# Output projection, second norm and router of an attention and expert kernel in blocks of 128 tokens

### What does this kernel compute?

```python
x = x + attention(layernorm(x), ctx)      # B, S, D = 32, 112, 512; 16 heads; 375 keys of 128
# attention: q (b,s,h,:) against rotated keys, softmax over 375 keys,
#   ctx_c = einsum('bhsl,bld->bhsd', attn, kv_rope)
#   out   = (ctx_c by w_kc_kv, per head) @ Wo.T    -> per head a folded 128 x 512 matrix
x = x + experts(layernorm(x))             # 64 experts, top 8 of them for each token
# logits = x @ router_w.T ; weights = the 8 largest of softmax(logits), divided by their sum
# tokens are numbered over (position, batch); an expert takes its first 64 tokens in that order
```

### What does the change do?

Columns of a unit are ordered (token, head), so that a unit is 32 tokens with all 16 heads. Four units make a block of 128 tokens, over batch borders. The context is written to `[128, head, 128 tokens]`, the output projection takes a whole block for each head, and residual, norm, logits and routing work on 28 blocks of 128 rows. The running count per batch, which was a VectorE sum of masks, becomes one or two small matmuls (`count`) that shift and cut the masks of a block, a VectorE sum from PSUM and a GpSimd copy. The queries are read with a stride. The list of steps is unrolled for all 112 units. One pair of experts instead of two is loaded ahead of the loop's end.

```diff
-NU = GB * H * S // UC
+UT = UC // H
+NU = B * S // UT
+TB = B * S // P
+UB = P // UT
...
-        summed, normed, routed = batch_at(3), batch_at(4), batch_at(5)
-        heads = heads_of(t - 3) if has(t - 3) else []
+        summed, normed, routed, ended = (block_at(lag) for lag in (9, 10, 11, 12))
+        k, quarter = divmod(t - 6, UB)
         for j in range(BLK):
             if t < NU:
                 s += [("scores", (t, j)), ("exp", (t, j))]
+            if j == 0:
+                if routed is not None:
+                    s.append(("logits", routed))
+                if ended is not None:
+                    s += [("count", b) for b in range(B) if (S * b + S - 1) // P == ended]
...
-            s += [("out", (t - 3, *heads[k])) for k in range(j * len(heads) // BLK, (j + 1) * len(heads) // BLK)]
             if j == 2 and normed is not None:
                 s.append(("ln2b", normed))
-            if j == 1 and routed is not None:
-                s.append(("logits", routed))
-            if j == 2 and has(t - 2):
+            if 0 <= k < TB:
+                s.append(("out", (k, quarter * BLK + j)))
+            if j == 2 and 0 <= t - 2 < NU:
                 s.append(("ctx", t - 2))
+            if j == 2 and routed is not None:
+                s.append(("route", routed))
             if j == 3 and t < NU:
                 s += [("rinv", t), ("norm", t)]
-        if routed is not None:
-            s.append(("route", routed))
...
-            elif kind in ("fa", "fo", "logits"):
+            elif kind in ("fa", "fo", "logits", "count"):
                 put((kind, n, 0), s_bank())
...
-        EARLY = 2
+        EARLY = 1
...
-                    for _, at, c, w in halves(n):
-                        last = nc.scalar.copy(ctxTh[:, c:c + w], banks[bank][:, at:at + w])
-                    last.then_inc(ctx_upper, 1)
+                    nc.scalar.copy(ctx_place(ctxTh, n), banks[bank][:, :].rearrange("p (q h) -> p q h", h=H)
+                                   ).then_inc(ctx_upper, 1)
...
-                    last = split(banks[OUT][0:S, :], [(ctxTh[:, c], ctxTl[:, c], w_oh[:, h, :], w_ol[:, h, :])],
-                                 h == 0, h == H - 1)
+                    last = split(banks[OUT][:, :], [(ctxTh[k % 2][:, h, :], ctxTl[k % 2][:, h, :], w_oh[:, h, :],
+                                                     w_ol[:, h, :])], h == 0, h == H - 1)
...
+                elif kind == "count":
+                    k, o = divmod(S * n, P)
+                    pe.wait_ge(moves_made, 2)
+                    pe.wait_ge(rt_step, RS * ((S * n + S - 1) // P) + 5)
+                    bank, m = plan.use(region, 0, kind, n)
+                    pe.wait_ge(free[bank], m)
+                    both = o + S > P
+                    last = nc.tensor.matmul(banks[bank][0:S, 0:E], moves[:, P + o:P + o + S], mask[k % 2][:, :],
+                                            start=True, stop=not both)
+                    if both:
+                        last = nc.tensor.matmul(banks[bank][0:S, 0:E], moves[:, o:o + S], mask[(k + 1) % 2][:, :],
+                                                start=False, stop=True)
+                    last.then_inc(ready[bank], 1)
```

More of the change, by code:

```diff
@@ L47, with pieces, first_unit, last_unit @@
 AHEAD = ("kvtr", "kvsplit", "qsplit")
-BELOW = 39500
+BELOW = 43200
 NS, NT, T0, ACC, OUT = 3, 3, 3, 6, 7
[L53 to L77, removed]
-    s = []
[L81 to L92, removed]
-        summed, normed, routed = batch_at(3), batch_at(4), batch_at(5)
-        heads = heads_of(t - 3) if has(t - 3) else []
-        if keys_at(2) is not None:
-            s.append(("rope", keys_at(2)))
+def pieces(n):
+    b, q = divmod(UT * n, S)
+    if q + UT <= S:
+        return [(b, 0, q, UT)]
+    return [(b, 0, q, S - q), (b + 1, S - q, 0, UT - S + q)]
+def first_unit(b):
+    return b * S // UT
+def last_unit(b):
+    return ((b + 1) * S - 1) // UT
+def loop_steps():
+    s = []
+    for t in range(NU + 9):
+        def block_at(lag):
+            k, r = divmod(t - lag, UB)
+            return k if r == 0 and 0 <= k < TB else None
+        keys = [i for i in range(1, B) if first_unit(i) - 2 == t]
+        summed, normed, routed, ended = (block_at(lag) for lag in (9, 10, 11, 12))
+        k, quarter = divmod(t - 6, UB)
+        s += [("rope", i) for i in keys]
         for j in range(BLK):
@@ L181, in put @@
             count[bank] += 1
-        loop = name in ("head", "body", "last")
+        loop = name == "loop"
         def s_bank():
@@ L210, in region @@
                 put((kind, n, 0), ACC)
-            elif kind == "out" and n[2] == 0:
-                put((kind, n[1], 0), OUT)
+            elif kind == "out" and n[1] == 0:
+                put((kind, n[0], 0), OUT)
             elif kind == "bank":
@@ L245, in attention_then_experts @@
     plan.region("plast", project_steps(False, True), 1)
-    plan.region("head", body_steps(True, False), 1)
-    plan.region("body", body_steps(False, False), NG - 2)
-    plan.region("last", body_steps(False, True), 1)
+    plan.region("loop", loop_steps(), 1)
     NQR = 4
@@ L254, in attention_then_experts @@
                 + [("bank", (1 + E // NPL, OUT))], 1)
-    outs_before = plan.before("head", 0, OUT)
+    outs_before = plan.before("loop", 0, OUT)
     UP, HTR, GTR, DOWN = 0, 2, 4, 6
@@ L306, in attention_then_experts @@
         kvTh1, kvTl1 = am("kvTh1", [P, LE], F32R), am("kvTl1", [P, LE], F32R)
[L307 to L310, removed]
+        qpf = [am(f"qpf{i}", [P, H, S]) for i in range(2)]
+        n2w = am("n2w", [P, ROW])
         negmax = am("negmax", [P, 2, BLK])
@@ L317, in attention_then_experts @@
         rs1 = am("rs1", [S, 2])
[L318 to L328, removed]
+        st2 = am("st2", [P, 6])
+        mv2 = am("mv2", [P, 2, 2])
+        ve2 = am("ve2", [P, 1])
+        rs2 = am("rs2", [P, 2])
+        negm = am("negm", [P, 1])
+        e8 = am("e8", [P, 8])
+        se = am("se", [P, 1])
+        rse = am("rse", [P, 1])
+        mask = [am(f"mask{i}", [P, E], BF16) for i in range(2)]
         run = am("run", [S, E])
@@ L370, in attention_then_experts @@
         kvTh, kvTl = [kvTh0, kvTh1], [kvTl0, kvTl1]
-        qpTh = [sm(f"qpTh{i}", [P, UC], F32R) for i in range(2)]
-        qpTl = [sm(f"qpTl{i}", [P, UC], F32R) for i in range(2)]
+        qpTh, qpTl = [], []
+        for i in range(2):
+            qpTh.append(sm(f"qpTh{i}", [P, UC], F32R))
+            qpTl.append(sm(f"qpTl{i}", [P, UC], F32R))
+        ctxTh, ctxTl = [ctxTh0, sm("ctxTh1", [P, H, P], F32R)], [ctxTl0, sm("ctxTl1", [P, H, P], F32R)]
+        x2 = [sm(f"x2{i}", [P, D]) for i in range(2)]
+        n2T = sm("n2T", [P, DCH, P])
+        moves = sm("moves", [P, 3 * P], BF16)
+        ex = sm("ex", [P, E])
+        rest = sm("rest", [P, E])
         soft.close()
@@ L531, in parts @@
             region_steps("plast", NPP - 1, project_steps(False, True))
[L532 to L535, removed]
+            region_steps("loop", 0, loop_steps())
         @block.sync
@@ L584, in project, with load_tile @@
                                      qst[c % 2][:, :, :, :].rearrange("p b h s -> p b (h s)")).then_inc(qs_out[c % 2], 16)
[L586 to L590, removed]
+            def load_tile(b):
+                sp.dma_start(qpf[b % 2][:, :, :], qp_rows[b].rearrange("p (h s) -> p h s", h=H)).then_inc(qp_in[b % 2], 16)
             project("phead", 0, project_steps(True, False))
@@ L600, in _, with loop @@
                 sp.wait_ge(qs_out[u], 16 * (4 * NPP))
-            sp.wait_ge(q_split, 1)
-            load_unit(0, 2)
-            def region_steps(region, g, steps):
+            for u in range(2):
+                sp.dma_start(x2[u][:, :], x_rows[u * P:(u + 1) * P, :]).then_inc(xr_in[u], 16)
+            def loop(steps):
                 for kind, n in steps:
                     if kind == "qsplit":
-                        if region != "last" or n < NU - 2:
-                            sp.wait_ge(q_split, g * NU + n + 1)
-                            load_unit(g, n + 2)
+                        b = pieces(n)[0][0]
+                        if n == last_unit(b) and b + 2 < B:
+                            sp.wait_ge(q_split, n + 1)
+                            load_tile(b + 2)
@@ L624, in region_steps @@
-                        if region != "last" or n < GB - 2:
-                            sp.wait_ge(rows_out[u], 16 * b - 16 * u + 48)
-                            sp.dma_start(x2[u][:, :], x[b + 2]).then_inc(xr_in[u], 16)
+                        rows = slice(n * P, (n + 1) * P)
+                        sp.wait_ge(free[OUT], outs_before + n + 1)
+                        sp.dma_start(out[rows, :], x2[u][:, :]).then_inc(rows_out[u], 16)
+                        sp.wait_ge(weight_done, n + 1)
+                        sp.dma_start(n2_rows[rows, :], n2w[:, :]).then_inc(rows_out[u], 16)
@@ L628, in load_experts @@
+                        if n + 2 < TB:
```

(130 more changed lines are left out.)

98 lines of the change are left out of this document (38 added, 60 removed).

### What did one profiled run look like?

How to read it: one execution, slowest core, us unless ns; L and a number is a source line. 1 busy time by engine, 2 the same in 40 slices (tenths; PEclk the granted TensorE clock), 3 DMA queues, 4 the chain that set the end, 5 groups by cost and what they waited for, 6 DMA issues and landing times.

```text
span 1740.4 us, 27411 instructions
## 1 busy us (share of the span) xinstructions
PE 1585.3 (91%) x8677; PEld 1233.2 (71%) x8677; DVE 987.4 (57%) x2253; ACT 757.5 (44%) x1895; POOL 679.3 (39%) x556
## 2 busy tenths in 40 slices
PE   6899999899999999999999999999999867777776
PEld 5677777788888888888888788888888743333332
DVE  3556564566666666666666666666666542323322
ACT  2333333655555555555555555555555311111111
POOL 1000000655555555554554555454555212222322
PEclk8999999999999999999999999999999968888888
DMA  7644453214221111121112111211211059988885
GB/s 245 208 162 157 160 171 135 65 46 145 73 62 47 57 59 53 46 61 57 52 46 72 46 51 56 59 48 56 59 50 47 29 173 292 304 285 284 290 290 128
DMA packets 78703, 205.58 MB, mean 118 GB/s; under 512 B 8491, under 2 KB 34373, under 8 KB 71429
## 3 DMA queue, kind: packets, MB, share of 16 engines
q1 hardware_dynamic: 68702, 184.92, 32.6%
q0 software_dynamic: 7264, 18.09, 4.5%
q10 hardware_dynamic: 2630, 1.43, 0.3%
HBM read 150.52 MB, written 53.90 MB: 117 GB/s over the span
## 4 chain that ended last, share of the span: by engine, by line
PE 47%; DMA 16%; DVE 15%; issue 11%; ACT 9%; POOL 1%; DVEq 0%; ACTq 0%; POOLq 0%; SPq 0%
PE bank L1285 36%; DMA out_rows<-ysum,si 13%; ACT prob L779 5%; DVE probTl L914 5%; DVE negmax L904 3%; PE bank L1238 3%; ACT ctxTh L791 2%; DMA f_q<-in_wquery 2%; DVE ctxTl L920 2%; PE bank L1153 1%; DMA xg<-n_rows,gi 1%; PE bank L1384 1%; PE bank L1277 1%; DVE mask L981 1%; ACT qpTh L808 1%
## 5 line engine op out<-in xcount | busy, mean ns | idle before, releaser
L779 ACT ACTIVATE prob<-bank,negmax 128x375 f32<-128x375 f32 x448 | 255.8, 574 | 418.2 <-DVE negmax L904 418.2
L699 POOL TENSOR_TENSOR prob<-prob,rinv 128x1500 f32<-128x1500 f32 x112 | 301.0, 2687 | 258.5 <-DVE rinv L909 258.5
L704 POOL TENSOR_TENSOR qpTl<-qpf,qpTh 128x512 fp32r<-128x512 f32 x112 | 144.3, 1288 | 255.2 <-ACT qpTh L808 255.2
L904 DVE TENSOR_REDUCE negmax<-bank 128x1 f32<-128x375 f32 x448 | 226.8, 539 | 27.6 <-PE bank L1285 19.8
L914 DVE TENSOR_TENSOR probTl<-bank,probTh 125x512 fp32r<-125x512 f32 x336 | 211.1, 684 | 16.3 <-ACT probTh L786 16.0
L920 DVE TENSOR_TENSOR ctxTl<-bank,ctxTh 128x512 fp32r<-128x512 f32 (+1 forms) x128 | 78.5, 624 | 239.0 <-ACT ctxTh L791 239.0
L1285 PE MATMUL bank<-w_oh,ctxTh 128*112 128x512 f32 x512 | 203.2, 397 | 2.9 <-DVE x L939 1.5
L1285 PE MATMUL bank<-w_ol,ctxTh 128*112 128x512 f32 x512 | 202.1, 395 | 0.0
L1285 PE MATMUL bank<-w_oh,ctxTl 128*112 128x512 f32 x512 | 202.0, 395 | 0.0
L786 ACT CAST probTh<-bank 125x512 fp32r<-125x512 f32 x336 | 173.7, 594 | 1.3 <-PE bank L1238 1.3
L1285 PE MATMUL bank<-probTh,kvh 125*128 125x512 f32 (+1 forms) x384 | 148.8, 387 | 26.6 <-DVE kvTl L930 26.6
(11 more groups left out here) (144 smaller groups left out, 2932.3 us busy)
## 6 DMA issues: line engine op xcount, KB each, us to landing
w13s<-in_w SPq DMA_DIRECT2D x32, 1536.0 KB, 7.7
qp_rows<-qst SPq DMA_DIRECT2D x32, 896.0 KB, 4.2
qpf<-qp_rows SPq DMA_DIRECT2D x96, 256.0 KB, 2.7
w2s<-in_w SPq DMA_DIRECT2D x32, 768.0 KB, 10.4
f_q<-in_wquery SPq DMA_DIRECT2D x16, 544.0 KB, 4.1
n_rows<-n2w SPq DMA_DIRECT2D x32, 252.0 KB, 2.4
xs<-in_x SPq DMA_DIRECT2D x32, 224.0 KB, 4.3
x<-in_x SPq DMA_DIRECT2D x32, 224.0 KB, 2.6
```

Of the source, the lines that this page charges most:

```text
L699: nc.gpsimd.tensor_tensor(prob[n % 2][:, :, :], prob[n % 2][:, :, :], rinv[:, n % 2, :].rearrange("s (h l) -> s h l", l=1).broadcast_to([P ...
L704: nc.gpsimd.tensor_tensor(qpTl[n % 2][:, :], qpf[n % 2][:, :], qpTh[n % 2][:, :].bitcast(F32), ALU.subtract).then_inc(q_split, 1)
L779: nc.scalar.activation(prob[n % 2][:, j, :], banks[bank][:, 0:L], ACT.Exp, bias=negmax[:, n % 2, j:j + 1], accum_out=rsum[:, n % 2, j:j + ...
L904: nc.vector.tensor_reduce(negmax[:, n % 2, j:j + 1], banks[bank][:, 0:L], AX.X, ALU.max, negate=True).then_inc(max_done, 1)
```

### What were the times without the change?

| | |
|---|---|
| time, median of 3 | 1740.47 us |
| profiled execution, its own time | 1742.28 us |
| span of its trace | 1740.4 us |
| TensorE busy in the span | 1585.3 us (91%) |
| TensorE busy from 340 to 400 us (loop, unrolled part) | 58.32 of 60 us |
| TensorE busy from 600 to 800 us (loop body) | 193.58 of 200 us |
| VectorE, ScalarE, GpSimd busy from 600 to 800 us | 132.52, 111.30, 104.34 us |
| DMA share from 600 to 800 us, and from 1460 to 1740 us | 0.18, 0.85 |

### Did it help?

The edit cost 13.0% of the run time.

The kernel after takes 1965.07 us (median of 4 runs, 1958.13 to 1973.3) against 1740.4 us: 13% slower, ratio 1.130 with a 95% interval of 1.1247 to 1.1352. The forecast time was 1730 us.

The account below looks back on a forecast made before the run. TensorE was taken to bound the attention loop. The terms, -44 - 4 + 2 - 20 + 31 - 8 + 35 + 5, gave -3 us; 7 us lower for overlapping stalls made 1730 us, range 1692 to 1756 us.

Parts of the forecast that it names:

- the strided copies: Query reads and context writes with a stride, said to be on engines with slack; no time counted for them.
- The count's stall: Third score tile waits for the first one's bank: 0.7 us, up to 1.8, about 3 in four blocks; 35 us.
- The logits' stall: Logits behind the first score tile wait for the n2T copy: about 1.1 us in 28 blocks, 31 less 8 us.
- The work removed: Attention loop on TensorE: output matmuls save 44 us, logits groups 3.6 us, the route wait 20 us; counts cost about 2 us.
- the route wait: TensorE's 26.6 us wait on VectorE's route chain between exponentials and transposed halves; moving the chain was to save 20 us.
- the later filling: The pipeline fills later; together with the expert pair no longer loaded early, about 5 us added.
- The tail: Expert pair no longer loaded early, before the loop's end; together with later filling of the pipeline, about 5 us added.
- Stalls of neighbouring steps partly cover one another: In the attention loop, stalls overlap in part, so the likeliest case was put 7 us lower.
- The case to the other side: Each count stalls for its full 1.8 us and the route wait stays: about 1755 us; slower had chance 0.32.

### Why was the prediction wrong?

- **The main cause was put aside in one clause.** The kernel after took 1965.1 us against 1740.4 us, where 1730 us was forecast. The prediction said that the strided copies are on engines with slack and counted nothing for them. With every copy dense and all else as changed, the kernel took 1815.0 us: the strided copies cost 150 us of the 225 us rise. In the old kernel they alone cost 130 us (1869.0, one run, against 1739.1). Two things failed. The duration of a strided copy was not priced: with 512 columns, the two halves of the context went from 588 to 1078 ns (ctxTh, ScalarE) and from 692 to 1108 ns (ctxTl, VectorE), the upper half of the queries (qpTh, ScalarE) from 617 to 1122 ns. And slack was taken as given: VectorE and ScalarE were busy 66% and 56% of the loop before, but these shares do not show it. These copies stand in one ring: third exponential, ctxTh, ctxTl, maximum of the fourth tile, its exponential, transposes' evictions, next unit's maxima. A ring has as much slack as its own length leaves to the period of the unit, whatever the engines' shares. With the context copies alone made dense the kernel took 1839.4 us (one run), 126 us less. That the place of these two in the ring is the reason is read from the chain; no run moved them. The Trainium skill, "Advanced Engine Details and Errata", section "SBUF Cachelines", states 16-byte lines in SBUF and a penalty for accesses that each go to another line; the trace agrees, with 0.40 to 0.52 us more for 512 float32 columns on ScalarE and VectorE, at steps of 128 to 512 bytes alike. No run here has a step between 4 and 128 bytes.
- **The count's stall: mechanism right, size wrong.** The prediction said that a count, the small matmul of the running counts, takes a third turn of the score banks, and put 35 us on it, at 0.7 to 1.8 us each. It cost 103 us: with dense copies the kernel took 1815.0 us, and 1712.4 us (one run) with the count moved behind the last output head. Some 61 us of this are 26 waits of up to 2.9 us, and about 45 us are longer busy time of the same matmuls, at a mean granted clock of 0.95 instead of 0.99. The stalls took 2.1 to 2.5 us, and 2.9 us where the lower halves of the keys (kvTl and kvl) also stood in VectorE's queue ahead of the maximum. The prediction had no term for the clock.
- **The logits' stall: mechanism right, size a little small.** The prediction put 23 us net (31 - 8) on the wait of the logits, behind the first score tile, for the copy of n2T (the transposed second norm). With dense copies and the count already moved, moving the logits back gave 30 us (1712.4 to 1682.5 us); their waits before had been 24.9 us in 21 waits of up to 1.6 us.
- **The work removed: the total right.** Output matmuls, logits and the route wait were put at 44 + 4 - 2 + 20 = 66 us. With dense copies and both steps moved, placement began at 1332.1 us instead of 1398.5 us, 66 us earlier. In the loop TensorE's busy time fell by 53 us (1031.4 to 978.8) and its idle time by 13 us (39.6 to 26.2), where the terms give 46 and 20 us, and the later filling is inside these figures; that the total agrees to the microsecond is in part luck. That kernel still has some 11 us of waits at the key transposes.
- **The tail: too small.** From the first operation of placement to the end took 341.9 us before and 353.1 us after, and 350 to 355 us in the other kernels in blocks. The prediction gave 5 us to this and the filling together. That stage runs at a DMA share of 0.83 to 0.85, and one pair of experts more is loaded in it; that the pair is the cause was not tried by itself.
- **"Stalls of neighbouring steps partly cover one another": not shown.** The prediction took 7 us off for this; its stalls were those of the logits and the counts. No run moved the logits while the count stayed, so the overlap of these two is not known. Strides and places together cost 283 us, against 292 us for the two taken singly, a cover of 9 us within the spread of the runs.
- **The case to the other side was added up too low.** A full 1.8 us for each count, 3 us in the four blocks with two, and the kept route wait are 20 + 20 us on top of 1730, so 1770 us and not 1755. Even that is 195 us short of the measured time, as it too has nothing for the strided copies.

The wrong terms account for the result: 1730 us, 7 us for the cover, 150 us for the copies, 68 us more for the counts, 7 us for the logits and some 6 us for the tail are 1968 us, against 1965.1 us measured. The stalls were sized here with dense copies.

The first operation of placement, in the order before, after, and dense with both steps moved (durations in ns, then first and last start in us):

```profile
L1049 DVE TENSOR_SCALAR base<-bank x1: 225/225/225, 1398.5 to 1398.5; 112x64 bf16<-112x64 f32 x1
...
L1029 DVE TENSOR_SCALAR base<-bank x1: 225/225/225, 1606.3 to 1606.3; 112x64 bf16<-112x64 f32 x1
...
L1034 DVE TENSOR_SCALAR base<-bank x1: 225/225/225, 1332.1 to 1332.1; 112x64 bf16<-112x64 f32 x1
```

### What carries over to other kernels?

Before an access pattern is turned, price the copy with its new inner step, and then find the ring of queues that it stands in: an engine that is busy two thirds of the time may have no slack for it where its operations wait on one another once per iteration. A small matmul that borrows a turn of a bank rotation costs what the borrowed bank's reader still has to do; put it behind work that is longer than that. When a change holds a real gain and a larger loss, move one step or one layout at a time: here the kernel in blocks of 128 took 1682.5 us, 3.6% less than before, once both losses were out, though it leaves out the turn of the columns that the output projection needs. A layout that keeps the copies dense and the order right was not built. With the strided copies kept and the steps moved, the kernel took 1841.7 us (one run), still slower than before.

### What did the runs show of the hardware?

The clock fell behind a wait of 2.13 us, in a stage where TensorE is 85% busy. Stretches of the kernel after around one count (length, then busy time of PE, PEld, DVE, ACT, POOL, then the granted clock):

```profile
731.00:733.20 2.20, 0.07 (x2) 0.00 (x1) 1.97 (x5) 0.72 (x3) 2.20 (x3) 1.00 0.43 119
733.20:734.60 1.40, 1.40 (x7) 1.27 (x8) 0.55 (x1) 1.40 (x3) 1.32 (x2) 1.00 0.04 12
```

```profile
734.80:738.00 3.20, 3.20 (x17) 3.20 (x17) 0.00 (x0) 0.49 (x2) 2.66 (x3) 0.50 0.12 28
```

TensorE stood from 731.1 to 733.2 us, worked at full clock for over a microsecond, and only then went to half of it, 1.2 GHz, for 3.2 us of unbroken work. Matmuls of 256 columns ahead of and behind the change:

```profile
734.63 0.34 PE L1273 MATMUL bank<-probTl,kvh 125*128 125x256 f32 x1
...
735.20 0.41 PE L1273 MATMUL bank<-probTl,kvh 125*128 125x256 f32 x1
735.41 0.41 PE L1273 MATMUL bank<-probTh,kvl 125*128 125x256 f32 x1
```

In the slow stretch they start 0.21 us apart, which is 256 columns at 1.2 GHz. So a stall can be paid twice, once as idle time and once in the work behind it. It is not so each time. In the kernel with dense copies, the wait of the same length before 610.2 us had no such price:

```profile
608.00:610.20 2.20, 0.11 (x1) 0.00 (x0) 2.01 (x5) 0.71 (x4) 1.79 (x2) 1.00 0.39 119
610.20:611.60 1.40, 1.36 (x7) 1.23 (x8) 0.55 (x1) 1.05 (x3) 0.27 (x1) 1.00 0.00 0
611.60:615.00 3.40, 3.40 (x18) 2.86 (x17) 0.53 (x2) 1.25 (x3) 1.02 (x1) 1.00 0.00 0
```

What sets the two apart stays open. The Trainium skill, "TensorE: Matmul & The Clock Gate", section "What's actually happening", describes a gate that passes fewer clock pulses when the engine has been less busy; the trace agrees in its two levels, 1.00 and 0.50.

GpSimd felt the stride less: qpTl with 512 columns went from 1288 to 1540 ns, 20%, where ScalarE's qpTh went up by 82%. The Trainium skill, "GPSIMD Engine Reference", section "7. Performance pitfalls for Q7 kernels", gives about 50% for reads with a step over 8 bytes; here only one of two inputs is strided, and the measured 20% stands.
